# Issuing the load of x tiles 4 and 5 from ScalarE instead of SyncE

**Profile.** One profiled execution on the slowest core, in us unless ns is written; L12 is line 12 of the kernel. 1 busy time (PEld: TensorE's weight loads), 2 busy tenths in 40 slices (PEclk: granted clock), 3 DMA queues, 4 the chain that ended last, 5 costly groups with the idle time before them and its releaser, 6 DMA issues.

```text
span 55.0 us, 1730 instructions; the slowest of 8 cores (54.1 to 55.0 us)
## 1 busy us (share of the span) xinstructions
PE 48.2 (88%) x636; PEld 31.9 (58%) x636; DVE 45.7 (83%) x148; ACT 39.7 (72%) x82; POOL 37.2 (68%) x89
## 2 busy tenths in 40 slices
PE   4999979999995978999996989898999998999800
PEld 2334649979963665866564537344456387869300
DVE  3447039999999999999999999999999998499540
ACT  1998664676545959499989547998997998998100
POOL 4789300115999999994999989899603939941820
PEclk9999999999999999999999999999999999999999
DMA  0599781000000000000000000000000000020042
GB/s 0 163 325 39 162 292 56 0 0 0 0 6 6 12 0 0 0 6 0 0 12 0 0 0 0 0 0 12 0 0 0 0 0 12 0 48 0 12 95 48
DMA packets 2264, 1.79 MB, mean 33 GB/s; under 512 B 1232, under 2 KB 1872, under 8 KB 2256
## 3 DMA queue, kind: packets, MB, share of 16 engines
q1 hardware_dynamic: 1152, 1.26, 10.6%
q10 hardware_dynamic: 1104, 0.43, 2.9%
HBM read 1.43 MB, written 0.26 MB: 31 GB/s over the span
## 4 chain that ended last, share of the span: by engine, by line
DVE 48%; PE 16%; DMA 11%; POOL 7%; issue 7%; ACT 5%; SPq 1%; DVEq 0%; ACTq 0%; POOLq 0%
DVE block_max L938 23%; DMA xs<-x 11%; PE ps L1194 5%; DVE amax L481 3%; DVE stats L854 3%; PE ps L1172 3%; POOL summed L651 3%; PE ps L1123 3%; POOL raised L474 2%; ACT probs L799 2%; DVE unit_scale L985 2%; POOL quantized L661 1%; SPq L565 1%; PE ps L1205 1%; DVE newton L867 1%
## 5 line engine op out<-in xcount | busy, mean ns | idle before, releaser
L938 DVE TENSOR_REDUCE block_max<-ps 128x2 f32<-128x512 f32 (+1 forms) x40 | 22.8, 627 | 0.0
L799 ACT ACTIVATE probs<-ps,exp_scale 128x1024 f32<-128x1024 f32 (+1 forms) x20 | 19.7, 1027 | 1.9 <-PE ps L1172 1.7
L1123 PE MATMUL ps<-qk 48*128 48x256 f16 (+1 forms) x80 | 10.8, 260 | 0.3 <-DVE block_max L938 0.2
L1194 PE MATMUL ps<-probs,v_sb 128*17 128x128 f32 (+1 forms) x216 | 9.8, 310 | 0.0
L1172 PE MATMUL ps<-qk 50*128 50x128 f16 (+1 forms) x108 | 8.8, 235 | 0.4 <-DVE qk L548 0.2
L651 POOL TENSOR_TENSOR summed<-scaled,raised 128x256 f32<-128x256 f32 (+1 forms) x9 | 6.1, 700 | 0.9 <-PE ps L1138 0.9
L854 DVE BATCH_NORM_STATS2 stats<-xs 128x6 f32<-128x256 f32 x8 | 3.2, 420 | 4.0 <-DMA xs<-x 3.9
L1194 PEld LDWEIGHTS ps<-probs,v_sb 128*17 128x17 f32 x216 | 5.0, 97 | 2.5 <-issue 1.1
L661 POOL TENSOR_TENSOR quantized<-summed,raised 128x256 bf16<-128x256 f32 (+1 forms) x9 | 6.1, 697 | 0.3
L1123 PEld LDWEIGHTS ps<-qk 48*128 48x128 f16 x80 | 4.7, 94 | 2.7 <-DVE block_max L938 1.2
L1172 PEld LDWEIGHTS ps<-qk 50*128 50x128 f16 x108 | 4.8, 94 | 2.3 <-ACT probs L799 1.2
(11 more groups left out here) (142 smaller groups left out, 106.3 us busy)
## 6 DMA issues: line engine op xcount, KB each, us to landing
xs<-x SPq DMA_DIRECT2D x3, 256.0 KB, 6.3
xs<-x SPq DMA_DIRECT2D x2, 128.0 KB, 2.7
weights<-wqkv ACTq DMA_DIRECT2D x1, 192.0 KB, 2.9
out<-out_sb ACTq DMA_DIRECT2D x3, 64.0 KB, 1.7
table_sb<-table SPq DMA_DIRECT2D x1, 112.0 KB, 6.3
w_sb<-wffn SPq DMA_DIRECT2D x1, 64.0 KB, 6.0
out<-out_sb ACTq DMA_DIRECT2D x1, 32.0 KB, 1.5
out<-out_sb SPq DMA_DIRECT2D x1, 32.0 KB, 1.6
```

What stands on the lines that cost most here:

```text
L799: nc.scalar.activation(probs[:, k % PR, :, 0:w].rearrange("p (g b) n -> p b g n", b=PAIR_HEADS), ps[:, low:high + 1:high - low, 0:PAIR_HEA ...
L938: nc.vector.tensor_reduce(maxima, scores, axis=AX.X, op=ALU.max)\
L1123: ins = nc.tensor.matmul(words(half, PAIR_HEADS * w)[:, g * w:(g + 1) * w], qk[rows, i // CT, 1, g, q0:q0 + P], qk[rows, u, 0, g, 0:w], st ...
L1194: ins = nc.tensor.matmul(ps[32 * h:32 * h + VC, O_BANK, at:at + n * P], v_sb[:, j + m, h, :], probs[:, k % PR, h, m * n * P:(m + 1) * n * ...
```

**Timings so far.**

| | before |
|---|---|
| median of 3 runs | 56.54 us (56.5 to 56.75) |
| profiled execution, its own time | 56.77 us |
| its span (slowest core, core 1) | 55.0 us |
| spans of the eight cores | 54.1 to 55.0 us (core 0: 54.3) |
| one load's issue, on ScalarE and on SyncE | 0.41 and about 0.45 us |
| ScalarE idle until the weights land | 0.77 us on core 0, no such wait on core 1 |
| granted TensorE clock of each core | 0.989 to 1.000 |
| PE busy | 48.2 us (88%) |
| DVE (VectorE) busy | 45.7 us (83%) |
| ACT (ScalarE) busy | 39.7 us (72%) |
| POOL (GpSimd) busy | 37.2 us (68%) |
| SyncE's queue (q1) | 1.26 MB |
| ScalarE's queue (q10) | 0.43 MB |

**Computes.**

```python
def reference(x, Wq, Wkv_down, Wk_up, Wv_up, ffn_weight):     # x: 2 x 1024 x 256, f32
    xn = _layernorm(x, axis=-1)
    # attention: 16 heads of 16 dimensions, causal, rotary embedding on 12 of them
    q = xn @ Wq
    c_kv = xn @ Wkv_down                                       # latent of 64
    k, v = c_kv @ Wk_up, c_kv @ Wv_up
    qf, kf = concat(q_nope, rope(q_rope)), concat(k_nope, rope(k_rope))
    scores = where(causal, -inf, einsum('bhqd,bhkd->bhqk', qf, kf) / 4)
    attn = einsum('bhqk,bhkd->bhqd', softmax(scores), v)
    # "ffn": both operands quantized to fp8 e4m3 in blocks of 128 and back, then multiplied
    ffn = quant_dequant(xn) @ quant_dequant(ffn_weight).T
    return x + attn + ffn
```

**Patch.** The load of tiles 4 and 5 (number 3 of `X_LOADS`) is left out of SyncE's loop and issued by ScalarE, right behind the load of the attention weights and ahead of the table load. Its destination, its size, its semaphore and all waits on it stay as they are.

```diff
+ACT_LOADS = (3,)
...
             for k, (i0, n) in enumerate(X_LOADS):
+                if k in ACT_LOADS:
+                    continue
                 rows = x[i0 // CT * P:(i0 // CT + 1) * P, i0 % CT * EMBED:(i0 % CT + n) * EMBED]
                 sp.dma_start(xs[:, i0:i0 + n, :].rearrange("p t e -> p (t e)"), rows).then_inc(x_loaded[k], 16)
...
             act.dma_start(weights[:, 0:EMBED + 2 * COLS], wqkv).then_inc(w_loaded, 16)
+            for k in ACT_LOADS:
+                i0, n = X_LOADS[k]
+                act.dma_start(xs[:, i0:i0 + n, :].rearrange("p t e -> p (t e)"),
+                              x[i0 // CT * P:(i0 // CT + 1) * P, :]).then_inc(x_loaded[k], 16)
             nc.scalar.preload_act_table_set("natural_log_exp_and_others")
```

**After the run.** New time over old: 1.0089, so slower.

The changed kernel took 57.19 us (median of 14 runs, 56.91 to 57.62), the kernel before 56.73 us (14 runs, 56.43 to 56.87). The ratio is 1.0089, with a 95% interval of 1.0061 to 1.0117: the change costs 0.9%, which is 0.50 us by the ratio and 0.46 us between the two medians.

The account below looks back on a forecast made before the run. It took the kernel to be bound, where the change acts, by the arrival of x and then by VectorE. Its one term that counted, +0.35 us on the end, led to a forecast of 56.85 us, range 56.3 to 57.4 us.

Parts of the forecast that it names:

- The end moves about one to one with the statistics: At VectorE's statistics of x: any delay of them passes to the kernel's end about one to one.
- The slowest core has no slack behind tiles 2 and 3, core 0 has 0.6 us of later waits: At VectorE's statistics: core 0's 0.60 us of later waits absorb most of the delay; on the slowest core nothing does.
- The two loads run side by side, tiles 2 and 3 come up to 0.7 to 1.1 us later, and half of 0.7 us counts: Loads of x: two 256 KB loads overlap, tiles 2 and 3 up to 0.7 to 1.1 us later; +0.35 us.
- The term: At the end of the slowest core: +0.35 us for the later landing of tiles 2 and 3.
- 56.85 us: Whole kernel: the predicted time, range 56.3 to 57.4 us, with a chance of 0.53 for slower.
- The last tiles come no sooner: At the last loads of x: they land no sooner, as the total of bytes is the same.
- ScalarE's delay of 0.4 us costs nothing: On ScalarE ahead of its table load: one more issue of about 0.45 us costs nothing.
- The way to the other side, a second queue filling the starved stretch: Loads around 5 us, when 12 GB/s moved: all tiles about 0.5 us sooner, kernel 56.1 us; chance of faster 0.25.

**Why the kernel became slower, and where the prediction was right.**

The main cause: the load that was moved passes the load that VectorE needs first. In the changed kernel tiles 4 and 5 landed at about 5.7 us and tiles 2 and 3 at 8.16 us on the slowest core; VectorE sat idle for 2.82 us before these, as its list has tile 3 next. On the other cores the moved load was in about 0.6 to 1.5 us ahead. Against before, tile 3's statistics began 0.42 us later on the slowest core and 1.19 us later on the mean of the eight, and the whole rest of the kernel moved with the last statistics: 0.42 us later at its start, 0.5 us more span (0.09 us of it in the wait for the last store), 57.19 us instead of 56.73 us (ratio 1.0089). Three runs show that it is the order. Exchanging the two loads inside SyncE's one queue, with nothing changed on ScalarE, made the kernel 1.9% slower. Putting tiles 2 and 3 on ScalarE's queue instead, with the same extra issue and the same bytes in each queue, made no difference (ratio 0.9986, interval 0.9960 to 1.0011). With the loads as in the changed kernel but VectorE taking tiles 5 and 4 ahead of 3 and 2, about half of the loss came back (ratio 1.0037, interval 1.0002 to 1.0071).

Point by point:

- *The end moves about one to one with the statistics.* Right. The span is the start of the last statistics plus 44.3 to 44.5 us on all cores of both kernels.
- *The slowest core has no slack behind tiles 2 and 3, core 0 has 0.6 us of later waits.* Right. Core 0's waits for tiles 5 and 7 (0.19 and 0.41 us before) disappeared; tile 3's statistics there came 1.60 us later and the last ones 0.80 us later, so 0.80 us was absorbed.
- *The two loads run side by side, tiles 2 and 3 come up to 0.7 to 1.1 us later, and half of 0.7 us counts.* Right in direction, mis-sized on both sides. The mean over the cores was 1.19 us, above the bound. I had the two loads run side by side and end together, and in fact the moved one was in ahead of tiles 2 and 3 on every core. On the slowest core the delay was 0.42 us, as that core had been late before already. The term was put at +0.35 us, where the trace has 0.42 us and the times have 0.46 to 0.50 us. That it came near is in part luck: no row stood behind the halving, and half of 1.1 us would have been 0.55 us.
- *56.85 us.* The sum itself gives 56.54 + 0.35 = 56.89 us. Of the 0.34 us between 56.85 us and the measured 57.19 us, 0.19 us is the kernel before, which took 56.73 us in 14 runs and not 56.54 us, 0.04 us is this slip, and 0.11 us is the term being too small.
- *The last tiles come no sooner.* Nearly. On core 1 tiles 6 and 7 were issued at 2.11 us and took 6.7 us to land, so they were in at 8.8 us; before, they were issued at 2.58 us, took 6.4 us and were in at 9.0 us. They came 0.2 us sooner, on the mean of the eight cores too, and VectorE had no wait for them in the changed kernel.
- *ScalarE's delay of 0.4 us costs nothing.* No loss by it shows in the changed kernel: on core 1 its row mean (`meaned`) started at 4.08 instead of 3.65 us, and the rotation (`by_sin`) still followed the last statistics at once, 0.70 us after their start as before. Before:

```profile
3.65 0.42 ACT L701 ACTIVATE meaned<-weights 128x256 f32<-128x256 f32 x1
...
11.30 0.26 DVE L896 TENSOR_TENSOR by_sin<-ps,tabs 128x96 f32<-128x96 f32 x1
```

After:

```profile
4.08 0.42 ACT L708 ACTIVATE meaned<-weights 128x256 f32<-128x256 f32 x1
...
11.72 0.26 DVE L903 TENSOR_TENSOR by_sin<-ps,tabs 128x96 f32<-128x96 f32 x1
```

The experiments are less clean. Two extra copies on ScalarE made the kernel 0.5% slower, but through a gap of 0.31 us at 22 to 23 us, which the changed kernel doesn't have. A spare load of 2 KB behind the weights made it 0.6% slower, and its trace doesn't show where; a small part of the change's loss of this kind can't be excluded.

- *The way to the other side, a second queue filling the starved stretch.* It didn't come. On core 1 the changed kernel did move 131 GB/s at 5.0 to 5.5 us, where the kernel before moved 12, but then 0 in the next half microsecond (the last number of a row is GB/s, the one ahead of it the DMA share):

```profile
5.00:5.50 0.50, 0.50 (x3) 0.23 (x2) 0.36 (x2) 0.28 (x2) 0.33 (x2) 1.00 2.12 131
5.50:6.00 0.50, 0.50 (x3) 0.30 (x2) 0.00 (x0) 0.46 (x4) 0.50 (x2) 1.00 0.00 0
```

The Trainium skill says in "DMA: Bandwidth & Descriptors", section "Queues, rings and completion order", that each DMA engine takes packets in turn from the queue rows that have work for it. The trace agrees: on core 1 of the changed kernel, between 3 and 4 us, ScalarE's queue moved 0.24 MB and SyncE's 0.14 MB. ScalarE's queue had 192 KB of weights ahead of tiles 4 and 5, SyncE's had 256 KB of tiles 0 and 1 ahead of tiles 2 and 3, and the load with less ahead of it, which was also issued 0.45 us sooner, was in first, at about 5.7 us against 8.16 us. Which of the two made it first no run separates. The Trainium skill says in "DMA: Bandwidth & Descriptors", section "Rules for kernel authors", that spreading loads over issuing engines brings no bandwidth and only saves issue time. The run with tiles 2 and 3 on ScalarE's queue, ratio 0.9986, agrees.

**What to carry to other kernels.**

A load moved to another engine's queue leaves the order of the first one: ask when it is issued, what stands ahead of it in its new queue, and which load it will pass. If a second queue is used, give it the load that is wanted first. Even that need not gain anything: here the waits moved to later tiles and to TensorE. Work in a fixed order pays for the latest of its inputs, so compare the order of arrival with the order of the steps on every core, as the slowest core before can hide how much the others lose.

**What the runs showed of the hardware.**

- Two extra copies of 128x128 on ScalarE at 2.5 us went with a gap of 0.31 us between two ScalarE instructions at 22 to 23 us (1.08 instead of 0.77 us from start to start), on all eight cores, though no loss shows where the copies stood. What makes it stays open. The total alone would have been read as the price of the delay.
- Every core has a stretch between 4 and 6 us in which its loads nearly stop or slow down, in both kernels: the emptiest half microsecond moved 0 to 98 GB/s before and 0 to 135 GB/s after, where core 1 of the changed kernel moved 321 to 389 GB/s from 2.5 to 4 us. Its cause wasn't looked for.
- The same load lands at quite different times on the eight cores of one execution: before, tiles 2 and 3 took from 3.7 us (core 7) to 6.1 us (core 1) from issue to landing.
